# Second mask loaded later, into other space, and judged in eight parts; new step orders; 29 warm-up matmuls

**Profile.** One profiled execution on the slowest core, in us unless ns is written; L12 is line 12 of the kernel. 1 busy time (PEld: TensorE's weight loads), 2 busy tenths in 40 slices (PEclk: granted clock), 3 DMA queues, 4 the chain that ended last, 5 costly groups with the idle time before them and its releaser, 6 DMA issues.

```text
span 286.0 us, 9474 instructions; the slowest of 8 cores (277.9 to 286.0 us)
## 1 busy us (share of the span) xinstructions
PE 262.9 (92%) x4009; PEld 155.6 (54%) x4009; DVE 179.8 (63%) x367; ACT 168.7 (59%) x379; POOL 52.8 (18%) x116
## 2 busy tenths in 40 slices
PE   6699999749999999989999999999999999999950
PEld 2135456738476787544576656555545555556630
DVE  6136363300463435997857899999999999994020
ACT  2013616324013526454875599999998889989920
POOL 3489400004981003000100030100000100000000
PEclk9689999955555999995999999999999999999997
DMA  6970249993000000000000000000000000000000
GB/s 125 284 263 6 46 131 179 165 295 127 0 0 2 0 2 2 2 2 2 1 2 3 2 2 2 3 2 2 2 3 3 2 21 2 3 2 5 2 3 26
DMA packets 5298, 12.39 MB, mean 43 GB/s; under 512 B 657, under 2 KB 3998, under 8 KB 5154
## 3 DMA queue, kind: packets, MB, share of 16 engines
q1 hardware_dynamic: 5250, 11.73, 16.2%
HBM read 10.22 MB, written 1.49 MB: 41 GB/s over the span
## 4 chain that ended last, share of the span: by engine, by line
PE 64%; DMA 11%; POOL 7%; SPq 4%; DVE 4%; ACT 4%; issue 3%; POOLq 0%; ACTq 0%; DVEq 0%
PE s_psum L2009 19%; PE s_psum L1984 11%; PE s_psum L1944 10%; DMA s_mask<-in_mask 7%; PE s_psum L2056 3%; ACT s_probs L2141 3%; POOL s_mask L1756 3%; DMA s_hT<-in_ctxT 3%; POOL s_mask L1751 3%; DVE s_m_parts L2214 3%; PE s_psum L2069 3%; PE s_psum L1974 2%; PE s_psum L1931 2%; PE s_psum L1890 2%; PE s_psum L2091 2%
## 5 line engine op out<-in xcount | busy, mean ns | idle before, releaser
L2141 ACT ACTIVATE s_probs<-s_psum 128x512 f32<-128x512 f32 (+2 forms) x288 | 138.7, 556 | 32.0 <-PE s_psum L1974 23.3
L2214 DVE TENSOR_REDUCE s_m_parts<-s_psum 128x1 f32<-128x512 f32 x192 | 118.9, 681 | 10.1 <-PE s_psum L1944 9.3
L2009 PE MATMUL s_psum<-s_probs,s_values 128*9 128x128 f32 (+2 forms) x2048 | 80.6, 284 | 0.5 <-ACT s_probs L2141 0.4
L2009 PEld LDWEIGHTS s_psum<-s_probs,s_values 128*9 128x9 f32 (+2 forms) x2048 | 46.7, 94 | 26.3 <-issue 15.3
L2208 DVE TENSOR_REDUCE s_m_parts<-s_psum 128x1 f32<-128x330 f32 x64 | 27.9, 492 | 39.0 <-PE s_psum L1931 39.0
L1984 PE MATMUL s_psum<-s_queries,s_keys 50*128 50x256 bf16 (+1 forms) x416 | 44.6, 276 | 0.5 <-ACT s_probs L2141 0.2
L1944 PE MATMUL s_psum<-s_keys,s_queries 50*128 50x512 bf16 (+1 forms) x256 | 43.3, 343 | 0.2
L1984 PEld LDWEIGHTS s_psum<-s_queries,s_keys 50*128 50x128 bf16 (+1 forms) x416 | 17.8, 96 | 18.9 <-issue 4.4
L1715 POOL CAST s_m_pieces<-s_minus_m 128x4 bf16<-128x4 f32 x16 | 3.2, 200 | 117.2 <-DVE s_minus_m L2227 117.2
L1974 PE MATMUL s_psum<-s_queries,s_keys 18*110 18x128 f32 x384 | 19.3, 317 | 5.8 <-issue 5.5
L1944 PEld LDWEIGHTS s_psum<-s_keys,s_queries 50*128 50x128 bf16 x256 | 12.8, 94 | 17.5 <-issue 7.7
(11 more groups left out here) (127 smaller groups left out, 231.9 us busy)
## 6 DMA issues: line engine op xcount, KB each, us to landing
s_keys<-s_kp SPq DMA_DIRECT2D x2, 802.0 KB, 11.3
s_mask<-in_mask SPq DMA_DIRECT2D x2, 800.5 KB, 20.6
s_w_1q<-in_w_1q SPq DMA_DIRECT2D x1, 1280.0 KB, 15.1
s_hT<-in_ctxT SPq DMA_DIRECT2D x1, 1200.0 KB, 10.8
s_w<-in_w SPq DMA_DIRECT2D x1, 1024.0 KB, 19.6
s_keys<-s_kp SPq DMA_DIRECT2D x2, 401.0 KB, 14.7
s_kp<-s_pc_k SPq DMA_DIRECT2D x2, 300.8 KB, 4.6
s_w_qk<-in_w_qk SPq DMA_DIRECT2D x1, 512.0 KB, 5.7
```

What stands on the lines that cost most here:

```text
L2009: last = mm(out_ps[32 * j:32 * j + d], v, probs[0:k, unit % NPROB, c0:c0 + P], start=(kb == 0), stop=(kb == (NB0, L1.NKB)[JOBS[n][0]] - 1))
L2141: nc.scalar.activation(probs[0:k, unit % NPROB, 0:cols], bank(step[:3], i)[0:k, 0:cols], ACT.Exp, scale=SCALE[(L0, L1)[JOBS[n][0]]]).then_ ...
L2214: dve.tensor_reduce(m_parts1[:, n % M_RING, i, jj, c:c + 1], ps, AX.X, ALU.max).then_inc(scanned, 1)
```

**Old kernel.**

| | before |
|---|---|
| time, median of 3 (lowest to highest) | 289.98 us (289.48 to 291.07) |
| the profiled execution's own time | 287.83 us |
| its span, slowest core (all cores) | 286.0 us (277.9 to 286.0) |
| busy: PE, DVE, ACT, POOL | 262.9, 179.8, 168.7, 52.8 us |
| PE busy share, first and last fortieth | 6 tenths, 0 tenths |
| mean granted TensorE clock, dies 0 and 1 | 0.905, 0.916 |
| warm-up matmuls | 11 |

**Task.**

```python
# layer one: latents = x (8, 256, 256), x = ctx (8, 1601, 256)
h = concatenate([ctx, x], axis=1)
q = (x @ q_w + q_b); k, v = split(h @ kv_w + kv_b)
attn = where(mask, q @ k.T / DH, -inf)       # mask over the 1601 rows
a = softmax(attn) @ v @ out_w + out_b + x
x1 = gelu(rmsnorm(a) @ mlp_w1 + mlp_b1) @ mlp_w2 + mlp_b2 + x
# layer two
s = (x1 @ Wq + bq) @ (ctx @ Wk + bk).T * scale + mask_256x1601
out = layernorm((softmax(s) @ (ctx @ Wv + bv)) @ Wo + bo + x1) * gamma + beta
```

**Modification.** The second mask gets its own place over layer one's weights and keys, and no longer lies where the MLP's buffers are. It is loaded after the last layer-one fill has been read, instead of right after w_2; GpSimd compares and folds it in eight parts, with other steps between them. The first MLP step no longer waits for the judge. The first mask's tail is loaded earlier. The four engines' step orders and the banks are new; layer two's key projection ("C") comes later in TensorE's order, and the flag product ("K") much later. Maxima and transposed outputs are counted by a job's rank in its layer, with 12 output slots instead of 8. `PUT_AT = (4, 5, 6, 7)` puts the second block's jobs back to back behind the first's, so `JOBS` has the same order as before. The warm-up has 29 matmuls instead of 11. Of the order strings only their first lines and GpSimd's are shown.

```diff
+PUT_AT = (4, 5, 6, 7)
...
-T_RING = 8
-WARM = 11
-JUDGE_STEPS = 1 + 5 + 13 + 3
-
-
-JOBS = [(0, G, h) for h in range(QB) for G in range(L0.NG)] + [(1, G, h) for h in range(QB) for G in range(L1.NG)]
-NJOBS, N0 = len(JOBS), QB * L0.NG
+WARM = 29
+MASK_PARTS, MASK_COLS = 8, 401
+JUDGE_STEPS = 2 * MASK_PARTS + 1 + 4 + 9 + 3
+
+
+
+JOBS = [(0, G, 0) for G in range(L0.NG)] + [(1, G, 0) for G in range(L1.NG)] + [(1, G, 1) for G in range(L1.NG)]
+for at, G in zip(PUT_AT, range(L0.NG)):
+    JOBS.insert(at, (0, G, 1))
+NJOBS = len(JOBS)
+OF_RANK = [[n for n in range(NJOBS) if JOBS[n][0] == layer] for layer in range(2)]
+RANK = [OF_RANK[JOBS[n][0]].index(n) for n in range(NJOBS)]
+FIRST1 = OF_RANK[1][0]
 
 BANKS_OF = (4, 2)
 SCANS = {0: [0, 1], 1: [(jj, c) for jj in range(2) for c in range(3)] + [(None, 3)]}
 FILLS = {0: 2, 1: 7}
 PRODS = {0: 2, 1: 7}
-NORMS = [(0, 2 * m, 2 * m + 2) for m in range(4)] + [(1, N0 + 4 * m, N0 + 4 * m + 4) for m in range(4)]
+NORMS = [(0, OF_RANK[0][2 * m:2 * m + 2]) for m in range(4)] + [(1, OF_RANK[1][4 * m:4 * m + 4]) for m in range(4)]
+T_SLOT = [RANK[n] % 4 if JOBS[n][0] == 0 else 4 + RANK[n] % 8 for n in range(NJOBS)]
...
-    "C": [("k1", c) for c in range(2)], "F": [("split", n) for n in range(N0, NJOBS)], "I": [("rms", 0), ("rms", 1), ("std", 0), ("std", 1)],
-    "J": [x for h in range(QB) for x in (("q1", h), ("x1", h))], "K": [("judge",)]}
+    "C": [("k1", c) for c in range(2)], "F": [("split", n) for n in OF_RANK[1]], "I": [("rms", 0), ("rms", 1), ("std", 0), ("std", 1)],
+    "J": [x for h in range(QB) for x in (("q1", h), ("x1", h))], "K": [("judge", i) for i in range(MASK_PARTS + 1)]}
...
-    "AAAEAAECEFBGCGAEAEAFEBBFGHGHEHHEIDGFIDGHGHGDEHEHEIDIEFIGFKJEJJGHEJFGJEHGHEJJJFJGEHEEEIHGEEIEHGEFEEEHGEGEEHEGGIHEEHFGIHEGEIGEGHHEGEJHGEGFJEGG"
...
+    "AAAEAEAEAEFBGFBGBEAEAFGHECCGHEHHGFIDGIDGHGHEHHEIDIEFIEDGFJGJGJGHHEJEJEHHEIFJJJJFGEIEEEHGEEEHGEEFEEHGEEEHGEIGEHGEHGEHGEHFGEHGEHGEGHEFHGEHGEIH"
...
-    "CCKIJJFFIFFJJFFFFFFFIFFFFFI")
+    "CCIJJFFFKKKKFIKKKKKFJFJFFFFFFFFFFII")
...
-        w_qk0 = sb("w_qk0", [P, HALVES, 2 * H], F32)
+        with ExitStack() as early:
+            w_qk0 = sb("w_qk0", [P, HALVES, 2 * H], F32, early)
+            keys0 = sb("keys0", [P, L0.NG, KEYS0], F32, early)
+        mask_place = sb("mask_place", [P, HALVES * 2 * H + L0.NG * KEYS0], F32)
+        mask1 = mask_place[:, 0:QB * SC]
...
-        with ExitStack() as early:
-            mask1 = sb("mask1", [P, QB, SC], F32, early)
...
-                    if kind == "judge":
-                        pool.wait_ge(in_skip, 16)
-                        pool.tensor_copy(skip_f[:], mask_skip[:]).then_inc(judge_step, 1)
-                        steps = 1
-                        for row, n in ((skip_f, S_FIRST // 100), (mask1[:].rearrange("p b k -> p (b k)"), QB * SC)):
-                            if n > S_FIRST:
-                                pool.wait_ge(in_mask1, 32)
-                            pool.wait_ge(judge_step, steps)
-                            pool.tensor_scalar(row[:, 0:n], row[:, 0:n], 0.0, None, ALU.is_equal).then_inc(judge_step, 1)
-                            steps += 1
+                    if kind == "judge" and a[0] < MASK_PARTS:
+                        part = mask1[:, a[0] * MASK_COLS:min((a[0] + 1) * MASK_COLS, QB * SC)]
+                        if a[0] == 0:
+                            pool.wait_ge(in_mask1, 32)
+                            pool.wait_ge(in_skip, 16)
+                            pool.tensor_copy(skip_f[:], mask_skip[:]).then_inc(judge_step, 1)
+                            pool.tensor_scalar(part, part, 0.0, None, ALU.is_equal).then_inc(judge_step, 1)
+                        else:
+                            pool.tensor_scalar(part, part, 0.0, None, ALU.is_equal).then_inc(judge_step, 1)
+                            pool.wait_ge(judge_step, 2 * a[0] + 1)
+                            pool.tensor_tensor(mask1[:, 0:part.shape[1]], mask1[:, 0:part.shape[1]], part, ALU.mult).then_inc(judge_step, 1)
+                    if kind == "judge" and a[0] == MASK_PARTS:
+                        steps = 2 * MASK_PARTS
+                        pool.wait_ge(judge_step, steps)
+                        pool.tensor_scalar(skip_f[:], skip_f[:], 0.0, None, ALU.is_equal).then_inc(judge_step, 1)
+                        steps += 1
+                        for row, n in ((skip_f, S_FIRST // 100), (mask1, MASK_COLS)):
...
+                sp.dma_start(mask_tail[:], t["mask0"][:, S_FIRST:SC]).then_inc(in_mask, 16)
                 sp.dma_start(w_qk0[:], halves(t["w_qk0"])).then_inc(in_w, 16)
                 sp.dma_start(x_T, halves(t["xT"][0])).then_inc(in_x, 16)
                 sp.dma_start(hT[:, :, S_FIRST:SC], ctx_T[:, :, S_FIRST:SC]).then_inc(in_tail, 16)
-                sp.dma_start(mask_tail[:], t["mask0"][:, S_FIRST:SC]).then_inc(in_mask, 16)
...
+                sp.dma_start(w_o[1][:], halves(t["w_o1"])).then_inc(in_o1, 16)
+                sp.wait_ge(full["k0"], 2 * L0.NG)
+                sp.wait_ge(full["fill"], ACT_NTH["fill", OF_RANK[0][-1], 1, 3])
                 for i in range(QB):
-                    sp.dma_start(mask1[:, i], t["mask1"][0, i * P:(i + 1) * P]).then_inc(in_mask1, 16)
-                sp.dma_start(w_o[1][:], halves(t["w_o1"])).then_inc(in_o1, 16)
+                    sp.dma_start(mask1[:, i * SC:(i + 1) * SC], t["mask1"][0, i * P:(i + 1) * P]).then_inc(in_mask1, 16)
...
-                        if k == 0:
-                            act.wait_ge(judge_step, JUDGE_STEPS)
...
```

More of the change, by code:

```diff
@@ L114 @@
     "A": [("k0", G) for G in range(4)], "C": [("k1", c) for c in range(2)], "E": by_bank(JOB_LANES["scan"]),
-    "F": [x for n in range(NJOBS) for x in [("max", n)] + ([("place", n)] if n < N0 else [])],
+    "F": [x for n in range(NJOBS) for x in [("max", n)] + ([("place", n)] if JOBS[n][0] == 0 else [])],
     "I": [x for m in range(len(NORMS)) for x in [("norm", m)] + ([("stats", m % 4 // 2), ("scale", m % 4 // 2)] if m in (5, 7) else [])],
@@ L120 @@
     "A": [(kind, G) for G in range(4) for kind in ("q0", "k0")], "B": [("v0", b) for b in range(3)], "C": [("k1", c) for c in range(2)],
-    "D": [("v1", c) for c in range(4)], "F": [("place", n) for n in range(N0, NJOBS)], "G": by_bank(JOB_LANES["fill"]),
+    "D": [("v1", c) for c in range(4)], "F": [("place", n) for n in OF_RANK[1]], "G": by_bank(JOB_LANES["fill"]),
     "H": [("read", n) for n in range(NJOBS)],
@@ L161 @@
+    "GEHGEIGEGHEHHFGEHJGHEGEHGEJGEJGEHGEKHHHGEFHGEHGEJGEGJEGHEGHEGEHGHEGJEFGEJJGEGHJEGHEGHEGHEGHEGHEGFHEGEHIGEHGEHGEFHGEGHEHGEHGEHGEHGEHFGEHGEHGE"
+    "GHEGHEHGEGHEFGHEGHEGHEGHEGHEHGEGHEGHEFGHEGHEGHEGHEHGEGHEFHGEGHEHGGEHEGHEHGEHGGEHEGHEFGHEGHEGHEGHEGIIHEHHGEGHEGHHEGEHGFEHGEHGEGHEGHEGHEGHEFGH"
+    "EGIHGGGHHGFHGHHHGGHHHHGGHGHGHIGHGIHHHHHHIIII")
 DVE_ORDER = (
-    "AEEEEAEEEEFCFEEEECAEEEEFEEEEAFEEEEFFEEEEEIEEEFFEEEEEEEEIEEEFEEFEEEFJFKEEEEJJJJEEEEFJFEJEEEEEEEFFEEEEEEEEIEEEEEEFEEEEEEEEEEEEEEEEFIEEEEEEEEEJ"
@@ L163 @@
-    "EEEEFEEEEJEJEEJJEEEEEEFJEEEEEEEEEEJEEEEEEEEFEEEEEEEEEEEEEEEEEEFEEEEEEFEEEEEEEEEEEEIEEFEEEEEEEEEEEEEEFEEEEEEEEEEEEEEEFEEEEEEEEEEEEEFEEEEIEEEE"
-    "EEIEEEEEEEFEEEEEEIEEEEEEFEEEEEEEEEEEEEFEEEEEEEEEEEEEEFEEIEEEEEEEEEEEEFIII")
+    "AEEEEAEEEEFEEEEAEFEEEFFEEEEEEEEFAFEEEECCEEEEFFIEEEEEEEIEFEEEEFEJEEEFFJJJJEEEEJEEEEJEEEEFEFEEEIFFEEEEEEEEEEEEEEFEEEEEEEEEEEEEEEEEEEEEFEEEIEEE"
+    "EFEEEEEEEEEEEEEEFEEJEEEEEEEEEEJEEJEEFJEEJEEEEKJEEEEEEJFEEEEEEEEEEEEEEFEEEEEEEEEEEEEEIFEEEEEEEEEEEEEEEFEEEEEEEEEEEEEFEEEEEEEEEEEEEEFEEEEEEEEE"
@@ L165 @@
+    "EEEEEFEEEEEEEEEEEEEEEFEEEEEEEEEEEEEFEEIEEEEEEEEEEEEFEEEEEEEEEEEEEEFIIIIII")
 ACT_ORDER = (
-    "AAAAACBGGGGCGGGGAAABBGGGGGGHGGHDGGGIGDGGGGGGGGHGGGGDHDIIGGJGGJJJGJGGGGGGGJHGGGGJJJJGGGGHGGGGIHGGGGFGGGGGGHGGGGFGGIGGIGGGGGJGGGFGGJGGHGGJGGGG"
-    "GGJJHFGGJGGGGGGGGGGGGGGGGJGHGFJGGGJGGGJGGGGGGGGGGGGFHGGGGGGFGGGGGGGGGHGGGGGIFGGGGGGGGGGHGGGGGGFGGGGGGGGHGGGGGFGGGGGGGHGGGGGGFGGGGIGGGGGGHGGG"
-    "GGGGGFGGGGGGHGGGGGGFGGGGGGGGHGGGGGGGGGGGGFGGHGGGGFGGIGGGGGGGHGGGGGGFGGGGGHGGGGGGGGGHGGGGGGGGGHI")
+    "AAAAAABGGGGBGGGGBAAGGGGCCGGHGGHGGGGDGGGGIDGGGGGGHGGHDIIDGJGGGGGGGJGGGGJJGJGHGGJHJJJJGGGGIGGGGHGGGGFGGGGHGGGGGGGGGGFGGGGGGHGGFGGGGIGGGGIGGGGH"
@@ L169 @@
+    "FGGJGGGGGGJGGJGGJGGJHGGFGGGGGGGGJGGGGGGGGGGJFGGJJGHGGGGJGGGGGGGGGGFGGGHGGGGGGFGGGGGGGGHGGGGFGGGGGGGGGGHGGGGFGGGGGGGGGGHGGGGGGFGGGGGGGGHGGGGF"
+    "GGGGGGGGGGHGGGGGGGGFGGGGGGGHGIGGGGGGGGGGHFGGGGGGGGGGGGGGFGHGGIGGGGGFGGGHGGGGGGGGGGGHGGGGGGGGHII")
 POOL_ORDER = (
-    "CCKIJJFFIFFJJFFFFFFFIFFFFFI")
+    "CCIJJFFFKKKKFIKKKKKFJFJFFFFFFFFFFII")
 BANKS = (
-    "01234560213456012345601623450162345016324506132456013245610324561023456140235621430562143056214305621430536214053462105213046521360542136054"
@@ L173 @@
[L173 to L176, removed]
+    "01234560213456012345061234056412305264130526413025641320564132056413206541324016532401653240165234016524301652431065243521064352064321056432"
@@ new lines @@
```

(78 more changed lines are left out.)

3 lines of the change are left out of this document (removed).

**Predicted.** From 0 to 100 us TensorE was taken as the bound, busy nearly throughout and losing clock. Warm-up 2, mask 1 and earlier clock 3 us came off: 290.0 - 2 - 1 - 3 = 284 us, 273 to 292 in 8 of 10 cases.

**Effect.** Faster: a run takes 5.2% less time than it did.

| | before | after |
|---|---|---|
| time, median of 4 | 289.73 us (288.38 to 291.07) | 275.54 us (273.24 to 278.89) |
| ratio, 95% interval | | 0.948 (0.940 to 0.957) |
| the profiled execution's own time | 287.83 us | 278.89 us |
| spans of the dies (median of four cores) | 283.9, 283.9 us | 269.9, 268.0 us |
| mean granted clock of the dies | 0.905, 0.916 | 0.949, 0.965 |

What follows compares the result with a forecast made beforehand.

Steps and rivals of the forecast that it cites:

- the stop with its low clock might vanish: TensorE's idle at 55.67 us and the 0.50 clock from 60 to 90 us both go: up to 20 us faster.
- The low clock costs 18 us and the stop 5.5 us.: Slowest core, first 100 us: 36 us near half clock, matmuls taking twice their time, hold about 18 us; the idle 5.5 more.
- The mask's transfer and judge are worth 1 us, as TensorE was busy under them.: Layer one's MLP no longer waits for 20.16 us of mask transfer and some 14 us of judging: 1 us gained.
- The keys cause the stop, not the mask.: TensorE's stop at 55.67 us ends when small key transfers (83 GB/s) end and the mask's big ones (397 GB/s) run.
- The stop will move rather than vanish.: TensorE's stop at 55.67 us, 5.55 us long, is expected to move, since the keys blamed for it remain.
- Dense MLP products bring the clock back sooner: 3 us.: Dense MLP products may come earlier and end the low clock sooner, counted as 3 us.
- The warm-up gives 2 us.: At the start, 29 warm-up matmuls end near 10 us; the first two key products run at full clock: about 2 us.
- The strongest way to slower: Warm-ups end at 13.5 us, first products 5 us late, stop and low clock remain, GpSimd's splits behind late mask: 294 us.

**Why the prediction was half right.**

The forecast was 284 us, 273 to 292; measured were 275.54 us. The direction held and the time lay in the range, but the gain was 14 us where 6 were counted. The range reached that far because the stop with its low clock might vanish, for up to 20 us; that case was named, but not forecast, and it is near to what happened. The step that failed is the one that kept the stop and gave back only 3 us of its low clock.

The main cause of the outcome: TensorE keeps its full clock through layer one's small matmuls, and nothing holds up the MLP behind them. On core 3 the granted clock from 50 to 100 us went from 0.62 to 0.97, and the first queries of layer two are ready 22 us earlier (13 to 22 us over the eight cores). Two limits had to go together, as four kernels with the old step orders show ("keys" are layer two's keys, stored to DRAM and loaded back):

| | keys at their time | keys 15 us later |
|---|---|---|
| mask behind the keys, MLP waits for it | 288.9 us | 304.3 us |
| mask loaded first | 286.8 us | 272.8 us |

One edit alone gave 2 us, the other alone cost 16 us, and both gave 16 us.

- *The low clock costs 18 us and the stop 5.5 us.* A little too large. The small matmuls took 1.7 to 1.8 times their time and not twice (1.48 us against 0.84), which makes some 16 us of the 37 at half clock, an estimate. With the stop and most of the low clock gone, both edits together took 16 us off.
- *The mask's transfer and judge are worth 1 us, as TensorE was busy under them.* Measured alone, 2 us. The size was near, the reason was not: TensorE was busy under the chain because it ran at half clock. The flag was made at 86.3 us, and TensorE, slowed, came to the flag product at 87 us. With both edits it comes there at 69.4 us on core 3. Against a flag that is ready at 86.5 us that is a wait of 17 us, an estimate, which the slow clock hid. With the keys late and the mask left behind them it stood still for 29 us on core 0; the mask landed some 15 us later there, which leaves 14 us, an estimate as well.
- *The keys cause the stop, not the mask.* Right. With the mask out of the queue the stop stayed, 2.4 to 5.3 us; with the key loads left out it was gone and the time was 277.3 us. The instruction packets show how: none between 40.3 us and 57.9 us on core 3, and TensorE went on 1.4 us behind the next one's landing. The reason given for it was a misreading, and there the right answer was luck: the 83 GB/s from 55 to 60 us were taken for small transfers of keys, but the key loads go in 96 packets of some 25 KB, which had all begun before 55 us, and the small packets from 57 us on are those of w_2, a weight of the MLP.
- *The stop will move rather than vanish.* This step failed. The gap between two blocks is about as long as before (58 to 74.5 us on core 3), but it now meets a stretch in which TensorE goes through its instructions more slowly, 163 matmuls in 16.5 us and not 253 in 15.2, and the stop is 0 to 2.1 us by core. A late block costs only what TensorE has run out of meanwhile.
- *Dense MLP products bring the clock back sooner: 3 us.* The mis-sized term. The low stretch that began at 56.8 us and ended at 94.3 us on core 3, 37.5 us, is 3.4 us there now and 0 to 10 us on the others before 90 us. What is left of it does not follow the stop: on core 3 it began at 69.3 us, and the stop of 0.42 us came at 76.7 us. The first MLP product runs at 68.83 us and not at 90.64 us. With both edits of the table the same product runs at 70 to 76 us by core.
- *The warm-up gives 2 us.* Neither confirmed nor refuted: with 11 matmuls in the new kernel 276.4 us were measured against 275.5, 1 us by the medians and 2 us by the ratios to the kernel before, with intervals that overlap. The pace was guessed well: the 29 took 8.00 us and ended at 9.2 us, and the first key product took 1.30 us, as counted.
- *The strongest way to slower* had GpSimd's splits behind a late mask. The warm-up did not run as long, and no wait of TensorE for the splits shows. What the late mask does cost is seen at the flag: TensorE waits 3.6 us for it up to 143 us. That is about what core 3 gives back after its 22 us; that the one causes the other is not shown.

The Trainium skill, page "Runtime: NRT & Kernel Launch", section "Instruction fetch mechanics", says that an engine's instructions are fetched in blocks of 16 KiB by a DMA queue of the sequencer's own, and calls the cost "mostly hidden". This trace has such packets, 0.02 MB each. It differs on the cost: with the key loads in flight one block started 17.6 us after the last had landed, and the engine stopped for up to 5.55 us.

The Trainium skill, page "TensorE: Matmul & The Clock Gate", Part 1, says that the throttled state is the default and activity releases it. The runs agree only in part. The clock returned with the first MLP product, at 94 us on core 3 of the kernel before, and at 98 us, after a first return of 3 us at 88 us, on core 7 with the key projection put early. But between the stop and that product it stood at 0.50 on core 3 of the kernel before with TensorE busy, through the scans, fills and products of layer one. Five of the eight cores had it back for some 3 us at 78 to 87 us, ahead of the MLP, and lost it again.

What stays open: in the new kernel two things sit in the same edit, the later key traffic and the key projection's large products at 40 us between small ones. With the two steps put back early the kernel took 296.8 us, with a low clock of 27 to 48 us by core that began without a stop for instructions. In the old orders the later traffic, together with the early mask, is enough. How the new kernel's gain divides between the two was not settled. Nor was it why the loads hold the instruction block: the store of the same keys, 864 packets of under 2 KB, let a block through at 38.9 us, but no run changed the size of the loads' packets.

**What to carry to other kernels.**

A wait that the trace shows as short may be hidden by an engine that is slow for another reason; before calling it worth nothing, ask when the engine would come there at full speed. Where a low clock begins, look at the instruction packets and at the waits for other engines just ahead of it. Try to move a load like these keys (2.4 MB in 96 packets) away from a stretch of many small matmuls, and toward large ones. And try two such edits together as well as one by one: here one alone cost 16 us, the other gave 2, and both gave 16.

**What the runs showed of the hardware.**

- A block of TensorE's instructions can be held by data transfers: on core 3 of the kernel before 17.6 us passed between the landing of one and the start of the next, with the general queue at 84% of 16 engines, and the engine stood for 5.55 us. With the key loads left out it was 11.7 us, and nothing stopped.
- A clock lost at 54 to 58 us stayed at 0.50 for 24 to 38 us on all eight cores of the kernel before, with TensorE at work behind the stop. Layer one's small matmuls (17 or 18 rows, or 17 columns) took up to 1.8 times their time, 1.48 us against 0.84 for eight of one kind.
- The clock fell without a stop as well: with the key projection put early, 24 matmuls in 2.85 us where 0.92 is usual, with no recorded idle over 0.15 us, stood at the start of 37.5 us at low clock on core 7. That this step caused the fall is not shown.
- A wait of 29.2 us for another engine's flag was put down to "issue" by the profile. The tile's own rows, and GpSimd's, told what it was.
